# Replacing an eleventh gather pass over the nodes by run totals kept on edge rows, in a graph network kernel

**Trace summary.** How to read it: one execution, slowest core, us unless ns; L and a number is a source line. 1 busy time by engine, 2 the same in 40 slices (tenths; PEclk the granted TensorE clock), 3 DMA queues, 4 the chain that set the end, 5 groups by cost and what they waited for, 6 DMA issues and landing times. The chain is left out here.

```text
span 8178.8 us, 73582 instructions
## 1 busy us (share of the span) xinstructions
PE 2713.3 (33%) x11024; PEld 1978.5 (24%) x11024; DVE 4021.2 (49%) x11951; ACT 1099.9 (13%) x2510; POOL 6046.1 (74%) x5912
## 2 busy tenths in 40 slices
PE   6643100000000000000000121489766666665698
PEld 1110000000000000000000111377655555555576
DVE  8866534333333433333333565477433333334588
ACT  0000000000000000000000000244322223222344
POOL 7777777777777777777777777774777787876676
PEclk9755555555555555555555555555655666565555
DMA  3323222222222222222222222343222222222333
GB/s 106 120 68 66 58 47 54 52 52 54 48 54 48 54 52 49 54 48 53 52 54 49 52 54 57 83 115 102 42 36 36 36 36 36 36 36 30 73 96 86
DMA packets 628665, 476.86 MB, mean 58 GB/s; under 512 B 362244, under 2 KB 501732, under 8 KB 628046
## 3 DMA queue, kind: packets, MB, share of 16 engines
q0 software_dynamic: 233648, 193.41, 16.8%
q1 hardware_dynamic: 386856, 249.27, 10.3%
q10 hardware_dynamic: 7990, 32.53, 1.2%
HBM read 280.19 MB, written 213.69 MB: 60 GB/s over the span
## 5 line engine op out<-in xcount | busy, mean ns | idle before, releaser
L640 POOL DMA_INDIRECT got<-run_sums,idx x3920 | 3779.6, 964 | 1228.0 <-issue 1206.8
L1043 DVE SCALAR_TENSOR_TENSOR sums<-sums,same,got 128x64 f32<-128x64 f32 x3920 | 1119.0, 285 | 529.3 <-DVE got L1115 174.9
L1113 DVE TENSOR_TENSOR got<-got,weight 128x256 f32<-128x256 f32 x882 | 375.3, 426 | 1879.6 <-DMA got<-run_sums,idx 1879.4
L1445 PE MATMUL ps<-sums,carry_sel 128*128 128x64 f32 x20 | 6.9, 448 | 3666.8 <-DVE sums L1043 3666.8
L1445 PEld LDWEIGHTS ps<-sums,carry_sel 128*128 128x128 f32 x20 | 5.0, 312 | 3669.8 <-DVE sums L1043 2154.6
L713 POOL DMA_INDIRECT aggr_src<-xw,m_add x392 | 656.0, 1673 | 179.3 <-issue 120.5
L1532 PEld LDWEIGHTS ps<-mean_h,xw 128*128 128x128 f32 x3136 | 603.3, 295 | 145.8 <-issue 145.8
L787 ACT ACTIVATE xw<-xw 128x1792 f32<-128x1792 f32 x14 | 23.5, 1682 | 4545.7 <-DMA xw<-xp 4545.7
L1532 PE MATMUL ps<-mean_h,xw 128*128 128x1 f32 x3136 | 611.9, 325 | 0.0
L700 POOL DMA_INDIRECT xw<-x,m_src x392 | 393.7, 1004 | 221.1 <-issue 118.6
L731 POOL DMA_INDIRECT xw<-msg_sums,e_idx x392 | 403.9, 1030 | 127.6 <-issue 123.0
(11 more groups left out here) (199 smaller groups left out, 5856.5 us busy)
## 6 DMA issues: line engine op xcount, KB each, us to landing
run_sums<-sums SPq DMA_DIRECT2D x980, 128.0 KB, 2.0
got<-run_sums,idx POOLq DMA_INDIRECT x3920, 2.6
xw<-x SPq DMA_DIRECT2D x98, 256.0 KB, 2.7
hot_src<-src_hi_rows ACTq DMA_DIRECT2D x28, 448.0 KB, 3.7
xw<-xp SPq DMA_DIRECT2D x14, 896.0 KB, 7.4
x<-sums SPq DMA_DIRECT2D x14, 896.0 KB, 4.5
aggr_src<-xw SPq DMA_DIRECT2D x49, 256.0 KB, 2.4
xw<-edge_attr SPq DMA_DIRECT2D x196, 64.0 KB, 2.3
```

The source lines that it names most:

```text
L640: pool.indirect_dma_start(got[b][:, t, :], None, table, OFF(ap=idx[b][:, t:t + 1], axis=0)).then_inc(gathered[b][t // CH], 16)
L1043: V.scalar_tensor_tensor(sums[b][:, t, :], prev, same[:, ds(g * U + t, 1)], got[b][:, t, :], ALU.mult, ALU.add).then_inc(scanned, 1)
L1113: V.tensor_tensor(rows_c, rows_c, bc(weight9[:, at], D), ALU.mult).then_inc(scaled, 1)
```

**Timings so far.**

| | us |
|---|---|
| median of three runs (8173.63 to 8175.03) | 8174.65 |
| the profiled execution's own time | 8180.51 |
| its span in the trace | 8178.8 |
| GpSimd busy over the span | 6046.1 (74%) |
| VectorE busy | 4021.2 (49%) |
| TensorE busy | 2713.3 (33%) |
| pass 0: first and last gather | 12.1, 534.5 |
| message stage: first gather, first add, last add | 5718.5, 5803.2, 7601.1 |
| node stage: first and last gather | 7607.3, 8135.1 |
| 6500 to 7000 us (messages): VectorE, TensorE, GpSimd busy | 199.0, 314.5, 399.2 |
| 7700 to 7900 us (node stage): VectorE, TensorE, GpSimd busy | 172.6, 183.4, 153.0 |

**Reference program.**

```python
def step(h, _):                                   # ten times
    agg = segment_sum(h[edge_src] * edge_weight[:, None], edge_dst, 50000)
    return 0.9 * agg + 0.1 * x, None
x1 = _layernorm(x + h)
h_nodes  = mlp(x1, self_layers)                   # 64 -> 128 -> 64
s, r = concat(src, dst), concat(dst, src)
messages = mlp(concat(x1[s], e), msg_layers)      # 96 -> 128 -> 64, both directions
aggr = segment_sum(messages, r, 50000)
out  = _layernorm(x1 + mlp(h_nodes * (1 + eps) + aggr, node_layers))
```

**Modification.** A first sweep gathers x of the destinations in edge order and stores it (`dst_x`); pass 0's gathered rows are stored too (`src_x`). Pass 9 stores only rows that end a run, times 0.9. The eleventh pass is gone. The message stage walks the columns from the last to the first, gathers the sources' run sums by `in_rows`, loads `src_x`, `dst_x` and its own run rows as blocks, spreads each run's total backwards, and makes x1 of both ends on the edge rows with a layer norm of its own. Totals and message sums go to one table of 128 floats a row, which a separate self stage behind the messages gathers in node order; it makes x1 and the self MLP. The node stage then loads blocks alone.

```diff
@@ gpsimd
+            for g in range(GROUPS):
+                b = g % 2
+                if g >= 2:
+                    pool.wait_ge(dst_stored[b], 16 * (g // 2))
+                for t in range(U):
+                    pool.indirect_dma_start(got[b][:, t, :], None, A["x"][:, :],
+                                            OFF(ap=dst_row_t[:, g * U + t:g * U + t + 1], axis=0)).then_inc(dst_got[b], 16)
 ...
-            for b in range(2):
-                gather_group(run_sums[LAST][:, :], K_STEPS, 0, b)
-            with pool.Fori(1, PAIRS) as i:
-                for b in range(2):
-                    pool.wait_ge(c_step, C_OPS * (2 * i + b - 2) + 1)
-                    gather_group(run_sums[LAST][:, :], K_STEPS, i, b)
 ...
                 for t in range(Q):
                     if live(r, ROUNDS):
-                        pool.indirect_dma_start(x_in[b][0][:, t, 0:D], None, x1[:, :],
+                        pool.indirect_dma_start(x_in[b][:, t, 0:D], None, run_sums[LAST][:, :],
                                                 OFF(ap=m_src[b][:, t:t + 1], axis=0)).then_inc(m_got[b], 16)
-                        pool.indirect_dma_start(x_in[b][1][:, t, 0:D], None, x1[:, :],
-                                                OFF(ap=m_dst[b][:, t:t + 1], axis=0)).then_inc(m_got[b], 16)
                     if live(y, ROUNDS):
 ...
                             pool.wait_ge(adds_done, 16 * (Q * y + t))
 ...
-            def node_gathers(r, b):
+            def self_gathers(r, b):
                 pool.wait_ge(e_idx_loaded[b], 8 * (r - b + 2))
 ...
                 for t in range(NS * Q):
-                    pool.indirect_dma_start(e_got[b][:, t, :], None, msg_sums[:, :],
+                    pool.indirect_dma_start(e_got[b][:, t, :], None, totals[:, :],
                                             OFF(ap=e_idx[b][:, t:t + 1], axis=0)).then_inc(e_gathered[b], 16)
@@ sync
+            def self_round(r, b):
+                if live(r, NROUNDS):
+                    if later(r, 2):
+                        sp.wait_ge(e_gathered[b], 8 * NS * Q * (r - b))
+                    sp.dma_start(e_idx[b][:, :], line(first_of)[:, nodes(r)]).then_inc(e_idx_loaded[b], 16)
+                    if later(r, 2):
+                        sp.wait_ge(ln_step, LN * (ROUNDS + r - 2) + 1)
+                    sp.dma_start(e_agg[b], xp_g[:, nodes(r), :]).then_inc(self_loaded[b], 16)
+                    sp.wait_ge(e_gathered[b], 8 * NS * Q * (r - b + 2))
+                    sp.dma_start(nsum_g[:, nodes(r), :], e_got[b][:, :, D:2 * D]).then_inc(sums_kept[b], 16)
+                y = r - 2
+                if live(y, NROUNDS):
+                    sp.wait_ge(ln_step, LN * (ROUNDS + y + 1))
+                    sp.dma_start(x1_g[:, nodes(y), :], e_x[b]).then_inc(x1_stored[b], 16)
+                y = r - 5
+                if live(y, NROUNDS):
+                    sp.wait_ge(out_ready, SELF[0] + NS * (y + 1))
+                    sp.dma_start(self_g[:, nodes(y), :], e_y[1 - b]).then_inc(self_stored[1 - b], 16)
@@ vector, message round
+            def run_total(r, b):
 ...
+                    for q in reversed(range(Q)):
 ...
+                            ins = V.scalar_tensor_tensor(m_tot[b][:, q, :], prev, same_next[:, at[q]],
+                                                         m_run[b][:, q, :], ALU.mult, ALU.add)
+            def edge_rows(r, b):
 ...
+                    dve.wait_ge(m_got[b], 8 * Q * (r - b + 2))
+                    V.scalar_tensor_tensor(x_in[b][:, 0:Q, 0:D], m_xs[b], 1.0 + ALPHA, x_in[b][:, 0:Q, 0:D], ALU.mult, ALU.add)
+                    dve.wait_ge(tot_step, Q * (r + 1))
+                    V.scalar_tensor_tensor(x_in[b][:, Q:2 * Q, 0:D], x_in[b][:, Q:2 * Q, 0:D], 1.0 + ALPHA, m_tot[b],
+                                           ALU.mult, ALU.add).then_inc(ln_step, 1)
 ...
+                run_total(r, b)
+                edge_rows(r, b)
+                    row_sums(r + 1, x_in[b][:, :, 0:D])
 ...
+                    row_centre(r + 1, x_in[b][:, :, 0:D])
 ...
+                    row_vars(r + 1)
 ...
+                    row_scale(r + 1, x_in[b][:, :, 0:D])
```

More of the change, by code:

```diff
@@ L39 @@
 NS = 2
-ADD_LAG = 6
-SELF_R = 2 * U // (NS * Q)
-assert PAIRS % 2 == 1 and SELF_R == 7 and U == 28
+ADD_LAG = 7
 X_PARTS = 20
@@ L62, in build_program @@
     run_sums = [dram(f"run_sums{i}", [NP + P, D]) for i in range(2)]
-    msg_sums = dram("msg_sums", [NP + P, D])
+    src_x = dram("src_x", [NP, D])
+    dst_x = dram("dst_x", [NP, D])
+    totals = dram("totals", [NP + P, 2 * D])
+    node_sums = dram("node_sums", [NP, D])
+    self_out = dram("self_out", [NP, D])
     x1 = dram("x1", [NP, D])
@@ L113, in build_program @@
         first_row_t = sb("first_row_t", [P, T], i32)
+        dst_row_t = sb("dst_row_t", [P, T], i32)
+        first_of_t = sb("first_of_t", [P, T], i32)
+        tail_row = sb("tail_row", [P, 1], i32)
+        tail_tot = sb("tail_tot", [P, D])
+        tail_len = sb("tail_len", [P, 1])
+        fix_half = sb("fix_half", [P, 1], i32)
+        end_row = sb("end_row", [P, 1], i32)
+        head_sel = sb("head_sel", [P, P])
         in_row_f = sb("in_row_f", [P, T])
@@ L181, in carve @@
             return a
-        xrow = [carve(U, D) for _ in range(2)]
-        x_in = [[carve(Q, D + DE), carve(Q, D + DE)] for _ in range(2)]
+        x_in = [carve(NS * Q, D + DE) for _ in range(2)]
+        m_run, m_xs, m_tot = ([carve(Q, D) for _ in range(2)] for _ in range(3))
+        y_sq = carve(NS * Q, D)
+        y_mn, y_v, y_sd, y_rs = (carve(NS * Q) for _ in range(4))
         xt = [carve(Q * P) for _ in range(NS)]
@@ L194, in build_program @@
         dsum = [carve(Q, D) for _ in range(2)]
-        e_agg, e_got, e_x1, e_x, e_y, e_sq, e_out = ([carve(NS * Q, D) for _ in range(2)] for _ in range(7))
+        e_got = [carve(NS * Q, 2 * D) for _ in range(2)]
+        e_agg, e_sum, e_self, e_x1, e_x, e_y, e_sq, e_out = ([carve(NS * Q, D) for _ in range(2)] for _ in range(8))
         f_mn, f_v2, f_sd_t, f_rs_t = (carve(NS * Q) for _ in range(4))
@@ new lines, in build_program @@
+        (const_pads, const_zeros, const_all, prep, first_ready, src_loaded, in_loaded, weights_loaded,
+         copied, eq_before_ps, before_done, before_kept, node_rows_written, scanned, carry_ps,
+         carry_ready, carry_added, hi_t_ready, hi_rows_written, hist_hot, hist_mm, look_loaded0,
+         look_loaded1, look_hot, look_mm, look_done, in_rows_ready, in_rows_written, masked, tail_got,
+         tot_step, t_done, xt_ready, h_done, ht_ready, msq_ready, v1_ready, v1c_ready, sq_ready, q_done,
+         sd_ready, rs_ready, scaled_u, u_ready, relu_ready, mean_sum, centred, usq_ready, var_ready,
+         sd2_ready, rs2_ready, normed, gained, out_ready, eq_ps, eq_ready, dsum_ps, dsum_ready, adds_done,
+         f_sq, f_sd, src_slot_ready, out_freed, passed_by, prep_ps, table_step, graph_step, weights_step,
+         scaled, ln_step, ln_act, f_row, f_norm, e_step, zeroed, x_copied) = [sem(n) for n in names]
@@ L281, in later @@
             return not isinstance(x, int) or x >= by
-        SELF = (0, ("self", "self"), NROUNDS)
-        MSG = (NS * NROUNDS, ("msg", "msg"), ROUNDS)
+        MSG = (0, ("msg", "msg"), ROUNDS)
+        SELF = (NS * ROUNDS, ("self", "self"), NROUNDS)
         NODE = (NS * (NROUNDS + ROUNDS), ("node", "node"), NROUNDS)
@@ L317, in wait_old, with block, column, nodes @@
                 eng.wait_ge(signal, value)
[L319 to L335, removed]
+        M_TAIL, S_TAIL, N_TAIL = ADD_LAG, 5, 4
+        def block(r):
+            return ds(r * -Q + (T - Q), Q)
+        def column(r, q):
+            return ds(r * -Q + (T - Q + q), 1)
+        def nodes(r):
+            return ds(NS * Q * r, NS * Q)
         def bc(a, n):
@@ L384, in _ @@
             for g in range(GROUPS):
+                sp.wait_ge(dst_got[g % 2], 16 * U * (g // 2 + 1))
+                sp.dma_start(dstx_g[:, g * U:(g + 1) * U, :], got[g % 2][:, :, :]).then_inc(dst_stored[g % 2], 16)
+            for g in range(GROUPS):
+                for c in range(CHUNKS):
+                    sp.wait_ge(gathered[g % 2][c], 16 * CH * (g // 2 + 1))
+                sp.dma_start(srcx_g[:, g * U:(g + 1) * U, :], got[g % 2][:, :, :]).then_inc(src_stored[g % 2], 16)
                 store_sums(0, 0, g // 2, g % 2)
@@ L393, in _, with store_ends @@
                 if g == 7:
-                    sp.wait_ge(table_ready, 1)
-                    sp.dma_start(line(node_rows), node_row_t[:, :]).then_inc(node_rows_written, 16)
+                    sp.wait_ge(table_step, 2)
+                    sp.dma_start(line(node_rows[:, 0]), node_row_t[:, :]).then_inc(node_rows_written, 16)
+                    sp.dma_start(line(first_of), first_of_t[:, :]).then_inc(node_rows_written, 16)
+            def store_ends(table, s, i, b):
+                for c in range(CHUNKS):
+                    sp.wait_ge(masked, CHUNKS * (2 * i + b) + c + 1)
```

(207 more changed lines are left out.)

500 lines of the change are left out of this document (192 added, 308 removed).

**Predicted.** GpSimd's issue of indirect DMAs was taken to bound nearly the whole kernel. The terms summed as 8175 + 507 - 629 - 172 + 830 + 35 = 8746 us; predicted 8750 us, between 8580 and 8890.

**Outcome.** Run time went up by 7.2%.

The changed kernel took 8764.49 us (8759.6 to 8766.44, four runs) against 8174.84 us in the runs beside it: slower, ratio 1.072, 95% interval 1.0702 to 1.0739. The forecast was 8750 us, between 8580 and 8890.

A forecast was written before the change was run, and what follows sets the result against it.

The forecast's parts named there:

- Sweep of destinations: Ahead of pass 0: 392 added gathers, as many as pass 0's 522 us, less what VectorE prepares meanwhile; +507 us.
- the step behind the 15 us: In the destination sweep: VectorE prepares work meanwhile, so the sweep was put at 507 us against pass 0's 522.
- Eleventh pass gone: After the ninth pass: the eleventh pass with the self MLP goes, 5089.2 to 5718.5 us, 629 us off.
- Messages: Message stage: eight of 12 indirect DMAs a round remain; 16.5 us, 98 rounds and lead give 1717 us, 172 off.
- a lead before the first add of 100 us: Message stage: 100 us of lead added to 98 rounds of 16.5 us, for 1717 us.
- Its floor of 16.1 us: Message round: adds wait for one another at 4.03 us, one gather fits in that wait; no round below 16.1 us.
- the forecast's doubt: Message stage: VectorE's work rises from 7.4 to some 12.3 us a round, with new waits, perhaps just as slow.
- Self stage: New stage: gathers, landing, stores, index load and wake-ups make 15.9 us, times 49, with 50 us of ramp: +830 us.
- Node stage: Last stage: loses its gathers, but VectorE and TensorE are nearly full and one addition is new; +35 us.
- The rival by which the change would have come out ahead: Messages at 12.5 us a round, self rounds at 11 us: about 8115 us; faster by over 0.2% given 0.02.

**Why the prediction was right.**

The change trades GpSimd's gathers for work in other places, and the kernel got 7.2% slower, 8764 us against 8175, because two stages that lie on the path were added and only one was removed. Taking the destinations' x in a sweep of its own costs as much as a pass, and the new self stage costs more than the eleventh pass that held the self MLP before.

- Sweep of destinations, forecast +507 us, as the 522 us of a pass less 15 that VectorE would prepare meanwhile: the first gather of pass 1 moved from 546.9 to 1056.2 us, +509. The sum was right and the step behind the 15 us was not: VectorE was busy 5.8 us in the sweep and prepared nothing. The sweep takes 495 us (29.4 to 524.7); it starts 17 us later than pass 0 did before, as GpSimd first waits 25 us for VectorE's destination rows; pass 0 became 8 us shorter (514 against 522), and the step from it to pass 1 5 us longer. That this adds up to the forecast is luck. With the sweep left out the kernel was 483 us faster than the unedited one on the same chip (8324 against 8807), and its pass 0 took 14 us longer.
- Eleventh pass gone, forecast -629 us: its whole stage fell away, 5089.2 to 5718.5 us, and messages started 15 us after the ninth pass's last gather.
- Messages, forecast -172 us for four indirect DMAs fewer of twelve in a round: -167. Each add waits until the one before has landed, and such a step took 4.03 us at the tail of the kernel before and 4.18 us on average afterwards, so four adds make a round of 16.7 us. The forecast had 16.5, and a lead before the first add of 100 us, which was 80. Its floor of 16.1 us was a little too high, as single steps of 3.95 us show. With two tables and two chains of adds (half of the added messages left out of the output) the kernel was 117 us faster (8691 against 8807), and the round went from 17.0 to 15.9 us; there GpSimd waits 319 us for TensorE's transposes behind VectorE's layer norm. So the forecast's doubt, that VectorE's round may be as slow, holds within about a microsecond: the gathers saved could bring little more without shortening that loop.
- Self stage, forecast +830 us, measured 879. SyncE waits for a round's gathers before it loads the indices of the next. The mechanism was right and this term was undersized: a round took 17.1 us where 15.9 were counted. From the last gather's issue to the next gather are 8.0 us in the round looked at: 2.9 to landing, 1.9 for three stores, 3.2 from the index load's issue to the gather. The landing had been taken at 2.6 us, the three stores at 1.2 in all and the load at 2.3 with some tenths to wake up. The load does land after 2.3 us (median); the wake-up is 0.9. Issuing the index load before SyncE waits for this round's gathers made the kernel 285 us faster (8522 against 8807) and the round 11.4 us.
- Node stage, forecast +35 us for one more addition on a nearly full VectorE, measured +3. The addition is there (VectorE busy 353 us in 400, against 342), and the round grew, but by 0.3 us and not by the 0.7 counted: 36 rounds took 393.1 us before (10.9 each) and 35 took 393.7 afterwards (11.2 each). Part of the new work fills time in which VectorE had waited for gathers, 10.8 us in the same 400. And the stage starts sooner without gathers: VectorE's first addition comes 6.0 us after the first load, against 11.6 after the first gather. This term was too large by 32 us, and it and the self stage's, too small by 49, partly made up for each other; that the total came within 14 us is in part luck.

The rival by which the change would have come out ahead, 8115 us, needed both the adds' landing hidden and the indices in time, and a message stage of 1325 us. With two chains of adds that stage still took 1645. With the first freed by two chains and the second by the earlier load, and the sweep left in, the sum of the edits is 8807 - 285 - 117 = 8405 us, still above the kernel before; only without the sweep too did a kernel come out ahead, 7928 us. That one leaves part of the computation out, so it shows where the time lies and is no better version.

The Trainium skill bears on the adds: its page "DMA: Bandwidth & Descriptors", section "Anatomy of one DMA — SWDGE (gpsimd) path", says that most of the fixed cost of a DMA from GpSimd is the time until the last byte is confirmed in the target memory. By that rule fewer gathers can't shorten a chain of dependent adds, and this trace agrees: an add lands after 3.2 us, bare adds step at 4.03 us and adds with one gather between at 4.18, so taking out the last gather too would gain 0.15 us a step. The same page, under "Rules for kernel authors", says that an accumulating DMA beside another write of the same bytes can lose one of them, and to wait for the earlier one's semaphore; no run here shows such a loss, since the two chains went to different tables.

**What to carry to other kernels.**

When DMAs are taken away from an engine, find the dependent chain under them first: a chain whose step is a landing keeps its length, and here four fewer DMAs of twelve in a round gave 9% of the stage. A gather moved out of a loop into a sweep of its own costs a full pass if no other engine has work then. In a new loop of loads, write down the order of one queue's waits; a wait for this round's result ahead of the next round's load cost 5.7 us in each of 49 rounds here.

**What was not expected of the hardware.**

The same changed kernel took 8764.5 us in its first runs and 8807.4 beside the experiments, 0.5% apart (whether the first was on another chip isn't recorded), while the kernel before differed by less than 0.1% (8174.8 and 8179.6). Of the 41.5 us between the two profiled spans 31.8 sit in the message stage (1722.0 and 1753.8 us, 1.8%), where the landing of each add is waited for; its median went from 3.2 to 3.3 us. Passes 1 to 9, where GpSimd waits for almost nothing but its own issue, differ by 9.7 us (4531.6 and 4541.3, 0.2%). So a chain of landings showed the difference between the two sets of runs far more than stages bound by issue; that the landings are its cause is argued and not shown. Small effects should be measured against a base run beside them: read against the first base, the gains of two edits here came out 43 us too small.
